# The last pass of two layer norms: scalar_tensor_tensor with a broadcast operand in place of tensor_scalar

### What is the reference?

```python
def _layernorm(x, axis=-1, eps=1e-05):
    m = jnp.mean(x, axis=axis, keepdims=True)
    v = jnp.var(x, axis=axis, keepdims=True)
    return (x - m) / jnp.sqrt(v + eps)
...
    x = L0_attn_x
    x = _layernorm(x + _L0_attn_ref(x, ...), axis=-1)
    x = _layernorm(x + _L0_ffn_ref(x, ...), axis=-1)
    return x
```

### Which lines change?

Each instruction of the pass subtracts the mean and multiplies by the reciprocal deviation, both one value per partition. Before, both come as per-partition scalars of a `tensor_scalar`. After, the mean stays a scalar and the reciprocal deviation is the second tensor operand of a `scalar_tensor_tensor`, read with a broadcast over the 128 channels. Both norms use the function, 4 instructions each, for 8 batch elements: 64 instructions.

```diff
                 def layernorm_apply(dst, which, done):
                     dve.wait_ge(s_rstd[which], upto(it, 1 + which, 1, 1))
                     for n in range(NT):
-                        ins = v.tensor_scalar(dst[:, n, :], res[:, n, :], mv[:, n, 0:1], rstd[:, n:n + 1],
-                                              ALU.subtract, ALU.mult)
+                        ins = v.scalar_tensor_tensor(dst[:, n, :], res[:, n, :], mv[:, n, 0:1],
+                                                     rstd[:, n:n + 1].to_broadcast([P, C]), ALU.subtract, ALU.mult)
                     ins.then_inc(done, 1)
```

### Where does the old version spend its time?

One profiled execution on the slowest core, in us unless ns is written; L12 is line 12 of the kernel. 1 busy time (PEld: TensorE's weight loads), 2 busy tenths in 40 slices (PEclk: granted clock), 3 DMA queues, 4 the chain that ended last, 5 costly groups with the idle time before them and its releaser, 6 DMA issues.

```text
span 1027.9 us, 19453 instructions
## 1 busy us (share of the span) xinstructions
PE 875.6 (85%) x5273; PEld 550.4 (54%) x5273; DVE 701.2 (68%) x1798; ACT 694.7 (68%) x1702; POOL 603.4 (59%) x752
## 2 busy tenths in 40 slices
PE   2676777998898988888998988899888988898896
PEld 1445444665565655555555555555555655565553
DVE  2676876778767776868758677777767777763432
ACT  3796977887676768676677777677677777662211
POOL 3674645766566656656567656667476755562242
PEclk9998987999999999999999999999999999999998
DMA  2701103100211003210030003110031002000200
GB/s 78 219 16 44 31 26 99 47 27 27 83 48 53 5 23 98 56 28 26 6 124 26 28 26 98 35 50 26 1 114 41 17 26 87 23 1 1 83 10 11
DMA packets 38889, 47.93 MB, mean 47 GB/s; under 512 B 5820, under 2 KB 25479, under 8 KB 38791
## 3 DMA queue, kind: packets, MB, share of 16 engines
q1 hardware_dynamic: 38790, 46.95, 15.3%
HBM read 38.39 MB, written 8.52 MB: 46 GB/s over the span
## 4 chain that ended last, share of the span: by engine, by line
PE 55%; DVE 20%; issue 14%; ACT 8%; POOL 1%; DVEq 1%; ACTq 0%; SPq 0%; POOLq 0%
PE dnbank L984 15%; PE upbank L971 11%; PE tbank L921 8%; PE misc L934 6%; PE sbank L1001 5%; ACT ering L672 4%; DVE modt L723 4%; DVE nmax L862 4%; ACT tring L600 2%; PE sbank L971 2%; DVE mid L787 2%; PE sbank L1003 2%; PE misc L944 2%; DVE osb L762 1%; DVE t L762 1%
## 5 line engine op out<-in xcount | busy, mean ns | idle before, releaser
L486 POOL TENSOR_TENSOR ering<-ering,rden 128x512 f32<-128x512 f32 (+3 forms) x512 | 358.5, 722 | 332.6 <-DVE rden L713 332.4
L672 ACT ACTIVATE ering<-sbank,nmax 128x512 f32<-128x512 f32 (+3 forms) x512 | 268.0, 527 | 92.5 <-DVE nmax L862 80.1
L600 ACT ACTIVATE tring<-tbank,hb,hs 128x512 f32<-128x512 f32 (+1 forms) x384 | 263.5, 709 | 84.7 <-PE tbank L921 71.2
L862 DVE TENSOR_REDUCE nmax<-sbank 128x1 f32<-128x512 f32 (+3 forms) x512 | 237.5, 485 | 117.7 <-PE sbank L1003 116.0
L723 DVE SCALAR_TENSOR_TENSOR modt<-tring,ha,tbank 128x512 f32<-128x512 f32 (+1 forms) x384 | 249.2, 649 | 76.3 <-ACT tring L600 63.8
L984 PE MATMUL dnbank<-mid,w2s 128*128 128x512 f32 x512 | 269.0, 608 | 2.7 <-DVE mid L787 1.6
L921 PE MATMUL tbank<-ident,ering 128*128 128x128 f32 x1280 | 209.4, 282 | 0.2 <-POOL ering L486 0.2
L1001 PE MATMUL sbank<-kstack,qstack 128*128 128x512 bf16 (+3 forms) x512 | 145.1, 316 | 71.6 <-ACT ering L672 50.8
L971 PE MATMUL upbank<-hTh,w1h 128*128 128x512 f32 x224 | 171.6, 766 | 32.5 <-DVE mid L787 19.3
L513 POOL TENSOR_TENSOR mid<-mid,rb 128x512 f32<-128x512 f32 x128 | 163.1, 1274 | 57.5 <-ACT mid L611 57.5
L921 PEld LDWEIGHTS tbank<-ident,ering 128*128 128x128 f32 x1280 | 148.8, 146 | 32.4 <-issue 9.6
(11 more groups left out here) (126 smaller groups left out, 813.5 us busy)
## 6 DMA issues: line engine op xcount, KB each, us to landing
rb<-route_scratch SPq DMA_DIRECT2D x64, 256.0 KB, 3.8
qstack<-q_scratch SPq DMA_DIRECT2D x192, 32.0 KB
q_scratch<-qpart SPq DMA_DIRECT2D x24, 128.0 KB, 2.4
k_scratch<-kpart SPq DMA_DIRECT2D x24, 128.0 KB, 2.3
kstack<-k_scratch SPq DMA_DIRECT2D x32, 96.0 KB
xa<-L_attn_x SPq DMA_DIRECT2D x8, 256.0 KB, 3.0
kstack<-k_scratch SPq DMA_DIRECT2D x32, 64.0 KB
rb<-L_ffn_W SPq DMA_DIRECT2D x1, 2048.0 KB, 14.5
```

What stands on the lines that cost most here:

```text
L486: g.tensor_tensor(e, e, rden[:, h % ERING, i:i + 1].to_broadcast([P, w]), ALU.mult).then_inc(s_prob, 1)
L600: a.activation(tring[:, n % TRING, 0:w], tbank[:, c, 0:w], ACT.Tanh, bias=hb[:, h:h + 1], scale=hs[:, h:h + 1]).then_inc(s_tanh, 1)
L672: a.activation(ering[:, h % ERING, P_OFF[q]:P_OFF[q] + w], sbank[:, (CHUNKS * h + Q_BANK[i]) % 2, Q_COL[i]:Q_COL[i] + w], ACT.Exp, bias=nm ...
L862: v.tensor_reduce(nmax[:, h % ERING, i:i + 1], sbank[:, (CHUNKS * h + Q_BANK[i]) % 2, Q_COL[i]:Q_COL[i] + w], AX.X, ALU.max, negate=True). ...
```

### How long did it take before?

| | |
|---|---|
| Median of 3 runs | 1026.79 us (1024.48 to 1031.82) |
| Span of the profiled execution | 1027.9 us |
| PE busy | 875.6 us (85%) |
| DVE busy | 701.2 us (68%) |
| ACT busy | 694.7 us (68%) |
| POOL busy | 603.4 us (59%) |
| Chain that ended last | PE 55%, DVE 20%, issue 14%, ACT 8%, POOL 1% |
| L762, the pass in question, 64 instructions | osb 25.0 us and t 24.2 us busy |
| L723 SCALAR_TENSOR_TENSOR, 128x256 f32 | mean 478 ns |

### What happened to the run time?

The kernel needs nearly the same time, 0.46% more.

The changed kernel takes 1032.86 us (1030.39 to 1034.39, 14 runs) beside 1027.74 us of the kernel before in the same comparison: a ratio of 1.0046, interval 1.003 to 1.0062. It became slower by 3 to 6 us, where 26 us less had been forecast. The span of its profiled execution is 1029.2 us.

What follows compares the result with a forecast made beforehand. The prediction took TensorE to wait for VectorE's gapless work in two short stretches per batch element. Savings of 8 x 2.0 + 7 x 1.8 = 29 us, less 3 us, left 26 us: 1001 us, range 991 to 1015 us.

Steps and rivals of the forecast that it cites:

- The old form waits for GpSimd: Mid-kernel norm passes: four instructions take 3.31 us against 1.12 us at the very end, held up while GpSimd works.
- Alone, the new form takes 1.2 us per pass: Norm pass: one 128x128 instruction of the new form some 315 ns, four overlapping in a row about 1.2 us.
- The new form does not wait for GpSimd: Norm passes beside GpSimd: 3.3 us falls to 1.2 us in 15 of 16 passes, 31 us of VectorE.
- The second support: Price of the new form: the 128x256 instruction at 478 ns, with 128x32 at 191 ns, puts 128x128 at some 315 ns.
- the strongest way to the other side: Norm passes: new form contends or broadcast lengthens it, 0.5 us more per pass, about 1035 us; slower had chance 0.03.
- Nearly all of a pass lies on the path: TensorE's waits of 2.03 us after the first norm and 1.78 us after the second: 29 us of the 31 us.
- the 3 us taken off for later waits: Deduction from 29 us, since the next wait (scores or the exponentials) would show in some elements; leaves 26 us.
- the 2.1 us that were to be won: Gain per mid-kernel norm pass, 3.3 - 1.2 us, expected in 15 of the 16 passes.

### Why was the prediction wrong?

- **The old form waits for GpSimd: right.** With GpSimd's three operations of that step cut to 8 columns, four `tensor_scalar` took 1.10 us in place of 3.31 us and the kernel, which leaves that work out, 990.3 us in place of 1028.1 us.
- **Alone, the new form takes 1.2 us per pass: right.** It was 1.14 us at the end of the kernel, 1.10 us with its input in PSUM and 1.12 us with GpSimd still.
- **The new form does not wait for GpSimd: wrong, and this step alone turned the forecast.** In the kernel after, the pass takes 3.48 us. The forecast leaned on a `scalar_tensor_tensor` of 128x32 with a median of 191 ns. In seven of its eight cases in the kernel before, GpSimd was idle (once, its last operation ended at 503.6 us and the instruction started at 506.2 us); in the eighth GpSimd was at work, and the instruction took 695 ns and ended 0.05 us behind GpSimd's. So it mostly had nothing to contend with, and its maximum was the telling number. The second support, the `scalar_tensor_tensor` of 128x256 with 478 ns, has its second tensor in PSUM. The rows of instructions that never stretch (384 `scalar_tensor_tensor` that weigh the probabilities, at most 749 ns; 128 of the hidden layer, at most 753 ns; 64 `bn_stats` of the norms, at most 296 ns) have one tensor in PSUM or only one tensor in SBUF; those that do (this pass; the `tensor_tensor` that splits hT, 693 ns at the median and 1335 ns the one time that GpSimd was at work beside it) have two tensors in SBUF or are `tensor_scalar` from SBUF to SBUF. With the residual sum kept in PSUM and the new form of the pass, none of 64 instructions was over 351 ns, the pass took 1.10 us and the kernel 991.2 us, 0.9665 of the kernel before (0.9613 to 0.9716).
- **What the forecast gave as the strongest way to the other side happened, at a third of its size.** It was that the new form contends likewise and a pass gets 0.5 us longer, with 1035 us; the pass got 0.17 us longer, and the kernel took 1032.9 us.
- **Nearly all of a pass lies on the path: right, and the 3 us taken off for later waits were not due.** Keeping the sum in PSUM took the passes from 49.2 us to 17.8 us of VectorE and the kernel down by 34 us (29 to 40): a price of 1.1 us per us, no discount. With the old form in PSUM the passes took 21.6 us and the kernel 26 us less (21 to 32), a price of 1.0.

**The main cause of the measured outcome.** The change replaced one form that takes turns with GpSimd by another that does so too. Three of the four instructions of a pass each wait for one of GpSimd's (0.8 to 1.3 us), as before; so the 2.1 us that were to be won stay lost. That much is shown: with the new form and the residual sum in PSUM the pass took 1.10 us, with GpSimd nearly still 1.12 us. The slowdown fits what the new form does with its turn: it ends 0.14 to 0.15 us after GpSimd's operation, the old one 0.08 to 0.09 us, so a pass is 3.48 us and not 3.31 us. By the groups of the page the passes take 51.6 us of VectorE after and 49.2 us before, 2.4 us more. At the prices that the runs gave (1.0 and 1.1 where 28 and 31 us were removed, 1.3 where four more statistics per pass added 5 us) this is worth 2.3 to 3.1 us, an estimate. The ratio of 1.0046 is 4.7 us, with 3.1 at the low end of its interval. By this estimate the longer turn accounts for the sign and for about half or more of the slowdown; no run isolates it. Whether some 2 us come from elsewhere is left open, and the run with the new form in the first norm alone (1.0033, 1.0007 to 1.0059) was not sharp enough to tell.

**Why its turn is longer** is inferred, not isolated. With the input moved from SBUF to PSUM, `tensor_scalar` went from 338 ns (GpSimd still) to 400 ns, also at the end of the kernel where nothing else runs (1.37 us for four), and `scalar_tensor_tensor` from 344 ns to 340 ns. So the old form seems to have a saving in SBUF that the new one has in neither place, and the 62 ns fit half of 128 elements at the 1.0 ns per element by which the weighing of the probabilities grows from 478 ns at 256 columns to 735 ns at 512. The difference of the turns, 0.06 us, is the same number. The Trainium skill, "VectorE: DVE Perf Modes", section "Mode 2×_2P", states that `tensor_scalar` on fp32 from SBUF to SBUF can read its one tensor through two ports and give two results per cycle, and that PSUM rules it out; the 338 and 400 ns agree.

**The rule that the forecast lacked.** Beside a busy GpSimd the new form took 3.48 us with two tensors in SBUF and 1.10 us with one of them in PSUM; the old form took 3.31 us from SBUF to SBUF and 1.35 us from PSUM. The Trainium skill, "SBUF — State Buffer", section "Who interferes with whom", says that a VectorE instruction with two SBUF inputs contends with a GpSimd instruction that reads SBUF, and that one with at most one SBUF input outside the two-port modes does not; of the two-port modes it says that they contend, and that whoever issues first has the shared ports for the whole instruction while the other blocks. The runs agree on these points. The broadcast operand, one value per partition, counts as a full tensor input in this. It was the only second tensor that the pass had, and the weighing of the probabilities, the same operation with its first tensor in SBUF as well but its second in PSUM, was never held up (384 cases, at most 749 ns).

### To carry to other kernels

Before an instruction of VectorE is put in place of one that GpSimd holds up, count its tensor inputs in SBUF: here `tensor_scalar` from SBUF to SBUF waited, and so did `scalar_tensor_tensor` and `tensor_tensor` with two of them, a broadcast one included; with one of the two in PSUM none of 64 waited. When the price of an instruction is read off a similar one, look at where that one's operands lie and whether GpSimd was at work beside it, and take a long maximum over a short median as a sign of contention. Where the producer's result is in PSUM already, leaving it there until its last reader is done gave 3.3% here with the new form and 2.6% with the old one.

### What was not expected of the hardware?

The gain of the PSUM variant, 34 us, is at its median more than the 31.4 us by which its passes got shorter, though its interval (29 to 40 us) holds both. The clock probably has a share in it. Stretches (window: us, busy us and count of each engine, granted TensorE clock, DMA share, GB/s) of the kernel after, during and behind the pass:

```profile
478.00:482.70 4.70, 2.62 (x14) 1.65 (x13) 4.70 (x9) 3.06 (x9) 4.22 (x5) 1.00 0.22 61
482.70:487.40 4.70, 4.55 (x18) 2.75 (x19) 2.46 (x6) 2.48 (x5) 0.97 (x2) 0.64 0.00 0
```

And of the kernel with the sum in PSUM and the new form:

```profile
466.00:470.50 4.50, 3.40 (x23) 2.38 (x22) 4.26 (x14) 3.97 (x11) 3.57 (x5) 1.00 0.37 114
470.50:475.50 5.00, 5.00 (x25) 3.03 (x24) 3.83 (x10) 4.50 (x12) 3.04 (x5) 1.00 0.00 2
```

In the kernel after, TensorE stood still for 2.18 us within the first stretch, and in the one behind it the mean granted clock is 0.64, that is, the level of 1.2 GHz for much of it. The kernel before does much the same behind its wait of 2.03 us, with a clock of 0.66:

```profile
485.00:490.00 5.00, 4.91 (x20) 3.06 (x21) 2.64 (x7) 2.62 (x5) 0.97 (x2) 0.66 0.00 0
```
A matmul with 512 columns of the split W1 took 0.63 us there and 0.40 us four microseconds later, both in the kernel after:

```profile
485.76 0.63 PE L971 MATMUL upbank<-hTl,w1h 128*128 128x512 f32 x1
...
489.71 0.40 PE L971 MATMUL upbank<-hTl,w1h 128*128 128x512 f32 x1
```

Where the sum stayed in PSUM, and TensorE's weight load waited 0.21 us for the pass, the clock stayed at 1.00. So a wait of TensorE can cost more than its length. Over the whole span the granted clock is 0.971 in the kernel after, 0.984 with the sum in PSUM and the new form, and 0.977 with the sum in PSUM and the old form.

The runs allow an estimate of what such a difference is worth. Three runs of the kernel with the sum in PSUM and the new form took 990.3 to 991.5 us at a clock of 0.984, and the fourth 995.4 us at 0.972. Of the old form with GpSimd nearly still, three runs took 987.3 to 988.5 us at 0.984 to 0.985, and three 992.1 to 992.6 us at 0.973 to 0.974. So 0.011 or 0.012 of clock went with 4 to 5 us, and of the 34 us some 4 or 5 may be the clock's. No run isolates it.
